# A projection product, the statistics and a reciprocal deviation set in another order during the start-up of a fused attention and feed-forward block

## The diff under test

The second product of batch 1 stands ahead of `pi_to_rows(0)` in TensorE's list, in place of eight padding transposes; the padding elsewhere is resized, and the first staging of batch 2 moves from between the output products to ahead of `logit_tokens(1)`. On ScalarE `save_w` is cut in two, and the copy of batch 1's first product follows the work on pi. On VectorE the splits of the two weights, the statistics of batches 2 and 3 and the coefficient steps of batch 1 change places. On GpSimd the reciprocal deviation of batch 2 is computed in two halves, one ahead of the bias additions and one behind `split_u(0, 0)`.

```diff
--- before.py
+++ after.py
@@ -65,7 +65,7 @@
     FIRST, LAST = -2, B + 2
     FILL = 2
     FIRST_ACT = 2
-    BEFORE_FIRST_TOKENS, BEFORE_PI, BEFORE_SPREAD, BEFORE_NEXT_SPREAD, BEFORE_STRIPS, BEFORE_TOKENS = 4, 8, 6, 5, 12, 4
+    BEFORE_FIRST_TOKENS, BEFORE_SPREAD, BEFORE_NEXT_SPREAD, BEFORE_STRIPS = 4, 2, 2, 22
 
     with ExitStack() as ctx:
         def sb(name, shape, dt=F32):
@@ -448,15 +448,17 @@
                 pool.wait_ge(stats1_ready, 2)
                 half_rstd(1, 1, ln1_stats, ln1, ln1_chain, rstd1_ready, slice(HT, TILES))
                 centre_f()
+                pool.wait_ge(second_stats_half, 2)
+                half_rstd(1, 0, ln1_stats, ln1, second_chain, second_rstd, slice(0, HT))
                 pool.wait_ge(smalls_loaded, 16 * (CH + 1))
                 pool.wait_ge(xn_ready, 2)
                 pool.wait_ge(first_xn, 2)
                 add_bias(0)
                 pool.wait_ge(xn_ready, 4)
                 add_bias(1)
+                split_u(0, 0)
                 pool.wait_ge(stats1_ready, 3)
-                half_rstd(2, 0, ln1_stats, ln1, ln1_chain, rstd1_ready)
-                split_u(0, 0)
+                half_rstd(2, 0, ln1_stats, ln1, ln1_chain, rstd1_ready, slice(HT, TILES))
                 pool.wait_ge(stats1_ready, 4)
                 half_rstd(3, 1, ln1_stats, ln1, ln1_chain, rstd1_ready)
                 pool.wait_ge(xn_ready, 6)
@@ -482,17 +484,25 @@
                 reach(act, staged, src_count)
                 nc.scalar.activation(dst, src, ACT.Copy).then_inc(done, 1)
 
-            def save_w(b, q, g):
+            def square_w(b, q, g):
 
                 h, c = divmod(g, CH)
                 cols = slice(h * HALF, (h + 1) * HALF)
-                bank = acc[:, g % 3]
                 if g == 0:
                     reach(act, u_ready, CH * (b - 1))
                 reach(act, w_done, GROUPS * b + g + 1)
-                nc.scalar.activation(w_sq[:, q, c, cols], bank, ACT.Square,
+                nc.scalar.activation(w_sq[:, q, c, cols], acc[:, g % 3], ACT.Square,
                                      accum_out=half_sq[:, q, c, h:h + 1]).then_inc(sq_ready, 1)
-                nc.scalar.activation(w_ch[:, q, c, cols], bank, ACT.Copy).then_inc(w_saved, 1)
+
+            def copy_w(b, q, g):
+
+                h, c = divmod(g, CH)
+                cols = slice(h * HALF, (h + 1) * HALF)
+                nc.scalar.activation(w_ch[:, q, c, cols], acc[:, g % 3], ACT.Copy).then_inc(w_saved, 1)
+
+            def save_w(b, q, g):
+                square_w(b, q, g)
+                copy_w(b, q, g)
 
             def u_high(b, c):
 
@@ -549,7 +559,9 @@
             def normalise(b, q, slot, h):
 
                 reach(act, xt_staged, 2 * (b - 1) + h + 1)
-                if h == 0 or (isinstance(b, int) and b == 1):
+                if b == 2 and h == 0:
+                    act.wait_ge(second_rstd, 2)
+                elif h == 0 or b in (1, 2):
                     reach(act, rstd1_ready, b + 1)
                 for t in range(h * HT, (h + 1) * HT):
                     ins = nc.scalar.activation(xn[:, t], x_tok[:, slot, t], ACT.Copy,
@@ -594,11 +606,12 @@
             act.wait_ge(xn_ready, 3)
             normalise(1, 1, 1, 1)
             exponents(0)
-            save_w(1, 1, 0)
+            square_w(1, 1, 0)
             pi_high(0)
             staged_hi(xt_staged, 4, half(xt_hi, 1), xt_hi_ready)
             save_pi_rows(0)
             own_rowsums(0)
+            copy_w(1, 1, 0)
             save_w(1, 1, 1)
             save_w(1, 1, 2)
             u_high(0, 0)
@@ -689,11 +702,14 @@
                                                in1=hi.bitcast(F32).rearrange("p c d -> p (c d)"),
                                                op0=ALU.mult, op1=ALU.subtract).then_inc(wt_lo, 1)
 
-            def split_f():
+            def split_f_hi():
 
                 dve.wait_ge(wt_staged, 3)
                 nc.vector.tensor_scalar(wf_hi[:].rearrange("p c d -> p (c d)"), spread[:, 0:512], 2.0, None,
                                         ALU.mult).then_inc(wf_hi_ready, 1)
+
+            def split_f_lo():
+
                 dve.wait_ge(wf_hi_ready, 1)
                 nc.vector.scalar_tensor_tensor(out=wf_lo[:].rearrange("p c d -> p (c d)"), in0=spread[:, 0:512],
                                                scalar=2.0, in1=wf_hi[:].bitcast(F32).rearrange("p c d -> p (c d)"),
@@ -740,8 +756,8 @@
                 ins = nc.vector.bn_stats(ln1_stats[:, slot % 2, t], x_tok[:, slot, t])
                 if t == TILES - 1:
                     ins.then_inc(stats1_ready, 1)
-                elif t == HT - 1 and isinstance(b, int) and b < 2:
-                    ins.then_inc((first_chain, second_stats_half)[b], 1)
+                elif t == HT - 1 and isinstance(b, int) and b < 3:
+                    ins.then_inc((first_chain, second_stats_half, second_stats_half)[b], 1)
 
 
             def coefficient_step(b, q, n):
@@ -951,39 +967,38 @@
                 ins = nc.vector.tensor_scalar(xn[:, t], x_tok[:, 1, t], ln1["rstd"][:, 1, t:t + 1], None, ALU.mult)
             ins.then_inc(xn_ready, 1)
             mask_temp()
-            for t in range(3):
+            for t in range(4):
                 first_stats(2, 2, t)
             for n in range(4):
                 coefficient_step(0, 0, n)
-            split_f()
+            split_f_hi()
             staged_lo(xt_hi_ready, 3, half(xt_lo, 0), half(xt_hi, 0), xt_lo_ready)
             softmax_top(0)
             softmax_shift(0)
-            weight_lo(1, wo_lo[:], wo_hi[:], spread[:, 512:1024])
+            split_f_lo()
             softmax_sum(0)
             softmax_inverse(0)
             softmax_scale(0)
-            first_stats(2, 2, 3)
+            weight_lo(1, wo_lo[:], wo_hi[:], spread[:, 512:1024])
             softmax_low(0)
             first_stats(2, 2, 4)
-            first_stats(2, 2, 5)
             staged_lo(xt_hi_ready, 4, half(xt_lo, 1), half(xt_hi, 1), xt_lo_ready)
             attention_sums(0, 0, 0)
             attention_hop(0, 0, 0)
-            first_stats(2, 2, 6)
+            first_stats(2, 2, 5)
             attention_hop(0, 0, 1)
             attention_hop(0, 0, 2)
             attention_u(0, 0, 0)
+            first_stats(2, 2, 6)
             first_stats(2, 2, 7)
+            attention_sums(0, 0, 1)
+            coefficient_step(1, 1, 0)
+            for n in range(3):
+                attention_hop(0, 1, n)
+                coefficient_step(1, 1, n + 1)
+            attention_u(0, 0, 1)
             first_stats(3, 3, 0)
-            attention_sums(0, 0, 1)
-            attention_hop(0, 1, 0)
             first_stats(3, 3, 1)
-            attention_hop(0, 1, 1)
-            attention_hop(0, 1, 2)
-            for n in range(4):
-                coefficient_step(1, 1, n)
-            attention_u(0, 0, 1)
             first_stats(3, 3, 2)
             split_u_parts(0, 1)
             first_stats(3, 3, 3)
@@ -1269,28 +1284,24 @@
             logit_tokens(0)
             project_w(1, 0)
             stage_xn(1, 1, xt_lo_ready, 3)
-
-            keep_busy(BEFORE_PI, 2)
+            project_w(1, 1)
             pi_to_rows(0)
             keep_busy(BEFORE_SPREAD, 2)
             pe.wait_ge(wt_lo, 3)
             pe.wait_ge(widen_ready, 3 + STRIPS)
             spread_pi(0, 0)
             head_totals(0)
-            project_w(1, 1)
             project_w(1, 2)
-            pe.wait_ge(w_saved, GROUPS + 1)
-            keep_busy(BEFORE_NEXT_SPREAD, 0)
-            spread_pi(0, 1)
             project_w(1, 3)
             pe.wait_ge(w_saved, GROUPS + 2)
+            keep_busy(BEFORE_NEXT_SPREAD, 1)
+            spread_pi(0, 1)
             keep_busy(BEFORE_STRIPS, 1)
             logit_strips(1, 1)
-            keep_busy(BEFORE_TOKENS, 1)
+            stage_xn(2, 0, xt_lo_ready, 4)
             logit_tokens(1)
             project_y(0, 0)
             project_y(0, 1)
-            stage_xn(2, 0, xt_lo_ready, 4)
             project_y(0, 2)
             pi_to_rows(1)
             project_y(0, 3)
```

## The program it belongs to

```python
x = x + attn(_layernorm(x), W_qkv, temp, W_out, b_out)
x = x + ffn(_layernorm(x), weight, disha)

# attn, 16 heads of 16 channels
w = (x @ W_qkv.T).reshape(B, N, h, d).transpose(0, 2, 1, 3)
norm = jnp.sqrt(jnp.sum(w * w, axis=-2, keepdims=True))
w_normed = w / jnp.maximum(norm, 1e-12)
logits = jnp.sum(w_normed * w_normed, axis=-1) * temp[None, :, :]
Pi = jax.nn.softmax(logits, axis=1)                      # over the heads
Pi_n = Pi / (jnp.sum(Pi, axis=-1, keepdims=True) + 1e-08)
dots = jnp.einsum('bhn,bhnd->bhd', Pi_n, w * w)[:, :, None, :]
out = -(w * Pi[..., None]) * (1.0 / (1.0 + dots))
out = out.transpose(0, 2, 1, 3).reshape(B, N, D) @ W_out.T + b_out

# ffn
result = jnp.einsum('bsd,od->bso', x, weight) + pooled(x) @ disha
```

## The kernel as it stood

| | |
|---|---|
| time, median of 3 | 402.73 us (402.14 to 402.77) |
| time of the profiled execution | 402.71 us |
| its span | 400.9 us |
| PE busy | 390.1 us, 97% |
| PEld busy | 356.5 us, 89% |
| DVE busy | 336.8 us, 84% |
| ACT busy | 289.5 us, 72% |
| POOL busy | 309.2 us, 77% |
| chain that ended last | PE 93%, DVE 3%, ACT 2%, issue 1% |
| granted TensorE clock, mean | 0.998 of full speed |

### Its profile

How to read it: one execution, slowest core, us unless ns; L and a number is a source line. 1 busy time by engine, 2 the same in 40 slices (tenths; PEclk the granted TensorE clock), 3 DMA queues, 4 the chain that set the end, 5 groups by cost and what they waited for, 6 DMA issues and landing times.

```text
span 400.9 us, 8348 instructions
## 1 busy us (share of the span) xinstructions
PE 390.1 (97%) x3019; PEld 356.5 (89%) x3019; DVE 336.8 (84%) x832; ACT 289.5 (72%) x641; POOL 309.2 (77%) x326
## 2 busy tenths in 40 slices
PE   8898999999999999999999999999999999999896
PEld 8676989899899989989898998989899998988895
DVE  5899988888888888988988898798889887787986
ACT  3687597795959779595977869597786969575341
POOL 2596478888797978889697888969788896945482
PEclk9999999999999999999999999999999999999999
DMA  7600020504013050502305050220505020201013
GB/s 264 226 29 2 4 102 2 210 2 185 27 79 132 2 211 1 208 4 99 114 1 212 2 210 2 108 103 2 210 2 211 0 106 3 105 2 78 29 78 133
DMA packets 6536, 35.07 MB, mean 87 GB/s; under 512 B 928, under 2 KB 1888, under 8 KB 2656
## 3 DMA queue, kind: packets, MB, share of 16 engines
q1 hardware_dynamic: 6496, 34.54, 23.1%
HBM read 17.76 MB, written 16.78 MB: 86 GB/s over the span
## 4 chain that ended last, share of the span: by engine, by line
PE 93%; DVE 3%; ACT 2%; issue 1%; POOL 0%; DVEq 0%; ACTq 0%; POOLq 0%
PE acc L1151 45%; PE acc L1140 21%; PE stage L1100 14%; PE logit L1195 4%; PE spread L1221 4%; PE spread L1100 2%; PE logit L1100 2%; PE acc L1100 1%; DVE xt_lo L684 1%; DVE ln_stats L740 1%; ACT xt_hi L483 1%; ACT xn L555 0%; PE logit L1228 0%; DVE x1t_lo L684 0%; DVE x L864 0%
## 5 line engine op out<-in xcount | busy, mean ns | idle before, releaser
L353 POOL TENSOR_TENSOR x<-x,z_scaled 128x512 f32<-128x512 f32 x60 | 77.2, 1299 | 14.1 <-ACT z_scaled L525 14.1
L340 POOL TENSOR_TENSOR u_lo<-u_ch,u_hi 128x1024 fp32r<-128x1024 f32 x29 | 69.9, 2410 | 8.5 <-ACT u_hi L501 8.5
L345 POOL TENSOR_TENSOR x_tok<-x_tok,bias 128x2048 f32<-128x2048 f32 x16 | 73.7, 4611 | 0.0
L1151 PE MATMUL acc<-wf_hi,x1t_hi 128*128 128x256 f32 x256 | 54.5, 294 | 1.6 <-DVE x1t_lo L684 1.5
L864 DVE TENSOR_TENSOR x<-x_tok,acc 128x512 f32<-128x512 f32 x64 | 42.3, 678 | 14.9 <-PE acc L1151 14.6
L1151 PE MATMUL acc<-wo_hi,u_hi 128*128 128x256 f32 x256 | 54.1, 293 | 0.4 <-ACT z_scaled L525 0.4
L371 POOL TENSOR_TENSOR ln_rstd<-ln_var,neg_half 128x8 f32<-128x8 f32 (+1 forms) x34 | 52.3, 1537 | 2.7
L483 ACT ACTIVATE x1t_hi<-stage 128x1024 fp32r<-128x1024 f32 (+1 forms) x32 | 32.1, 1002 | 30.3 <-PE stage L1100 30.3
L1151 PE MATMUL acc<-wf_hi,x1t_lo 128*128 128x256 f32 x256 | 51.6, 283 | 0.0
L1151 PE MATMUL acc<-wo_hi,u_lo 128*128 128x256 f32 x256 | 51.5, 283 | 0.0
L1151 PE MATMUL acc<-wo_lo,u_hi 128*128 128x256 f32 x256 | 51.4, 282 | 0.0
(11 more groups left out here) (117 smaller groups left out, 912.2 us busy)
## 6 DMA issues: line engine op xcount, KB each, us to landing
x_tok<-in_L_attn_x_dram SPq DMA_DIRECT2D x15, 1024.0 KB, 5.5
out_dram<-x SPq DMA_DIRECT2D x15, 1024.0 KB, 4.2
x_tok<-in_L_attn_x_dram SPq DMA_DIRECT2D x2, 512.0 KB, 5.3
out_dram<-x SPq DMA_DIRECT2D x4, 256.0 KB, 2.5
raw_q<-in_L_attn_W_qkv_dram SPq DMA_DIRECT2D x1, 256.0 KB, 4.8
raw_f<-in_L_ffn_weight_dram SPq DMA_DIRECT2D x1, 256.0 KB, 6.5
raw_o<-in_L_attn_W_out_dram SPq DMA_DIRECT2D x1, 256.0 KB, 6.8
bias<-in_L_attn_b_out_dram SPq DMA_DIRECT2D x1, 128.0 KB
```

What stands on the lines that cost most here:

```text
L340: nc.gpsimd.tensor_tensor(u_lo[:, c], u_ch[:, c], u_hi[:, c].bitcast(F32), ALU.subtract).then_inc(u_lo_ready, 1)
L345: nc.gpsimd.tensor_tensor(x_tok[:, slot], x_tok[:, slot], bias[:].unsqueeze(1).to_broadcast([P, TILES, D]), ALU.add).then_inc(biased, 1)
L353: nc.gpsimd.tensor_tensor(x1[:, q, pair], x1[:, q, pair], z_scaled[:, pair], ALU.add).then_inc(out_ready, 1)
L1151: ins = nc.tensor.matmul(acc[:, bank, j * D:(j + 1) * D], a[:, c, tok], w[:, c], start=(n == 0 and c == 0), stop=(n == 2 and c == CH - 1))
```

## Forecast, written ahead of the run

Up to about 50 us TensorE is almost always busy, partly padding, its length decided by chains across engines. Terms 0.35 - 0.35 + 0.15 sum to some +0.1 us: 402.8 us, range 402.1 to 403.5.

## Timing with the edit

New time over old: 0.9983, so close to no change.

| | before | after |
|---|---|---|
| time, median of 22 runs each | 402.72 us (401.97 to 403.47) | 401.93 us (401.56 to 402.74) |
| ratio after to before, 95% interval | | 0.9983 (0.9977 to 0.9989) |
| time of the profiled execution | 402.71 us | 401.93 us |
| its span | 400.9 us | 400.1 us |
| PE busy | 390.1 us, 97% | 388.6 us, 97% |

The kernel became faster: the medians differ by 0.79 us, the ratio stands for 0.68 us, and its interval for 0.44 to 0.93 us.

A forecast was written before the change was run, and what follows sets the result against it.

The forecast's parts named there:

- VectorE's way from the second attention sums to the second u: On VectorE, coefficient steps woven into the attention steps fill waits, gaining 0.3 to 0.4 us; second u starts near 37.2.
- a block of 0.92 us: VectorE's coefficient steps from 36.31 to 37.23 us before the change, the basis for estimating 0.3 to 0.4 us gained.
- The slip of the softmax weights' turn on TensorE: On TensorE, the weights' turn and both spreads of batch 0 come about 0.35 us later, behind the forwarded product.
- The three statistics ahead of the split of u: On VectorE, about 1.1 us replacing one statistic and 0.36 us idle; the split and first output product start 0.15 us later.
- TensorE's freed microsecond: About 1 us freed on TensorE between 40 and 47 us, almost all lost waiting for VectorE's low part of xt.
- everything behind would start where it did: After TensorE's wait to stage batch 2's second half, later work starts about as before.
- GpSimd: Slower risk: second half rstd of batch 2 at about 39.6 us; slipping a microsecond gives 403.6 us; slower chance 0.17.
- The faster outcome that the prediction named: VectorE's low part of xt comes about 0.9 us sooner, giving 401.9 us; chance of faster 0.14.

## Looking back

### Why the prediction was wrong

The prediction said 402.8 us, no change, and put 0.69 on that. The kernel became faster, 401.93 us, below the range's 402.1. The step that failed is the size of one term: VectorE's way from the second attention sums to the second u, put 0.35 us shorter, became 0.97 us shorter.

**The main cause of the gain** is that this way, from the start of the second attention sums to the start of the second u, took 3.03 us before (34.20 to 37.23) and 2.06 us after (33.79 to 35.85). The prediction had taken its 0.35 us from "a block of 0.92 us" whose steps would fill waits. Three things were in it. Weaving the coefficient steps between the attention steps was worth 0.58 us: with the steps in a block again, all else as changed, the way took 2.64 us, as operations that depend on each other start 0.18 to 0.20 us apart and those of two alternating chains 0.07 to 0.12 us. In that run the stretch from the first logit strips to the head totals of batch 1, which had gone from 25.39 to 24.96 us, was back at 25.29 us: 0.33 of its 0.43 us were lost. A statistic that stood between the first two attention steps had cost 0.22 us: they started 0.41 us apart before (35.46 and 35.87) and 0.19 us in the run with the block (35.03 and 35.22). The prediction left it out of the sum. The other 0.18 us were the first coefficient step's wait for the sum of the fourth square, which ended only just before 36.31: it started 0.26 us behind the last attention step, and 0.08 us behind it in the run with the block. The Trainium skill, in "VectorE: DVE Perf Modes", section "The DRAIN you can't avoid", says that the next operation does not start until the pipe has emptied, and that one which is not held starts earlier. The traces show the second case for the woven operations: they took 0.15 to 0.16 us each and started 0.07 to 0.12 us apart, so inside one another. The Trainium skill, in the same page's section "Rules for kernel authors", says to cut the count of chained operations and not the semaphores. Here the count stayed the same, and the order alone was worth 0.58 us.

**Why this needed the product order.** Weaving pays only if the square of the fourth projection product is early, and the prediction didn't connect the two. With the weaving alone put into the kernel before, the first coefficient step waited 0.89 us for that square, the way took 3.05 us and the stretch stayed at 25.41 us. The changed order has all four products of batch 1 done ahead of the second spread, and the last square ends at 34.6 us, before the sums end. Moving the second product ahead of the softmax weights' turn is worth 0.23 us of it: with this product alone back, the stretch was 25.19 us. The order also freed ScalarE, which the prediction did not weigh. Before, the copy of the fourth product ended at 36.76 us and GpSimd's reciprocal deviation of batch 2 at 36.73 us; only then could ScalarE scale with it (36.83 to 38.54), and the second u ended at 38.51 us. So ScalarE could not have taken an earlier u: a shorter way on VectorE needed the early product and the half-width rstd as well. After, ScalarE scales at 35.01 us and then waits 0.46 us for the second u. Both sides were run: with the reciprocal deviation in one piece again ScalarE's scaling started at 36.52 us, so the high part of a u that had started at 35.61 us came only at 38.13 us, and with ScalarE early but the steps in a block the stretch was 25.29 us. The fourth product back behind the second spread, all else as changed, was not run.

**The slip of the softmax weights' turn on TensorE**, behind the forwarded product, was forecast at 0.35 us. From the first logit strips the turn came 0.34 us later (5.17 us before, 5.51 after) and the second sums 0.28 us later: right.

**The three statistics ahead of the split of u** were forecast to cost 0.15 us net; they took 0.21 us, the difference between the gain at u (0.69) and at the split (0.48). That is near in size, but it did not reach the end: the second half of the split had waited for ScalarE before and no longer did, so the split itself became 0.20 us shorter. With the weaving alone, where the statistics moved too and the way stayed as long, VectorE's first softmax step came 17.93 us after the strips, against 17.91 before.

**TensorE's freed microsecond** was forecast to be lost in a wait for VectorE's low part of xt. It was: TensorE sat idle 0.91 us ahead of the staging of batch 2's second half. With batch 2's first staging put back between the output products, 0.87 us of work, the stretch was 24.97 us instead of 24.96. This claim held. What did not is that everything behind would start where it did: the low part itself came 0.43 us sooner.

**GpSimd** was forecast as a risk: a second half rstd (reciprocal deviation of batch 2) that ends at about 39.6 us, 0.3 us before ScalarE needs it. It ended at 38.78 us, and since everything else had come earlier it did bind: ScalarE waited 0.28 us for it, the exponents came late, and VectorE waited 0.60 us for them instead of 0.35. That took 0.25 us of the gain: VectorE's first softmax step was 0.68 us earlier, the sum of exponents 0.43 us. This path starts at the first u (31.68 us), goes by GpSimd's split of it and holds no second u, so a VectorE way that is shorter still should bring nothing by itself; no run tests that. With the rstd in one piece it is far worse: ScalarE waited 1.65 us ahead of its first scaling of batch 2, and the kernel took 403.11 us, 1.0013 of before.

**The sum again** with the measured terms, from the first logit strips: +0.28 (weights' turn) - 0.97 (sums to u) + 0.21 (statistics) = -0.48 at the split of u. The two halves of the split, no longer held up by ScalarE between them, gave 0.20 more, and the wait for the exponents took 0.25 back: -0.43 by these readings. All of it arrives at the head totals of batch 1, in the two profiles of the changed kernel against the four of the kernel before (24.96 and 24.97 us; 25.39 to 25.40 us).

**The faster outcome that the prediction named** was 401.9 us, if the low part of xt came about 0.9 us sooner. The time was met and the condition was not: from the first logit strips the low part came 0.43 us sooner, which by the same reckoning gives 402.3 us. That the two times agree is luck.

**What is shown, and what stays open.** Of the 0.79 us between the medians, with an interval of 0.44 to 0.93 us, the change's own stretch shows 0.43 us, just below that interval. The rest is not explained by it. Whole times are a blunt measure here: with batch 2's first staging put back, and a stretch as short (24.97 us), the ratio to before was 0.9992 (0.9984 to 1.0001), or 0.3 us. Two parts of the kernel with the same code in both vary from one execution to the next, by more than the stretch does. TensorE's 44 opening transposes took 6.36 to 7.94 us in four profiles of the kernel before and 6.64 and 6.91 us in two of the changed one (6.37 to 6.77 in four variants of it), and where they are late the strips start late (22.05 to 23.34 us). The steady part, from these head totals to the last ones, took 321.18 to 321.28 us before and 321.37 and 321.51 us after, which would even take 0.1 to 0.3 us of the gain back; but in the four variants it was 321.18 to 321.60 us. The medians would come out if the openings of the kernel before were longer on average by some tenths; the one at 6.36 us shows that they are not always longer. Whether there is such a difference of averages, and whether the steady part's is real, can't be said from these profiles. A forecast with the right stretch would have been 402.3 us.

### What to carry to other kernels

Two chains of small dependent operations on one engine cost far less alternating than one behind the other: price them by the distance between dependent starts, and check that each chain's inputs are there before the first step is woven in, because an in-order engine holds the other chain up as well. Work moved off TensorE brings nothing if a chain over other engines ends at the same moment; look for the next wait on that chain before counting it. Before a few tenths of a microsecond are put down to a change, compare a stretch between two fixed events inside the trace, which here repeated to 0.01 us while whole executions of one kernel spread over 1.5 us.

### What the runs showed of the hardware

The distance between starts of VectorE's small operations (1 to 4 elements in each partition, 0.15 to 0.17 us each) was 0.18 to 0.20 us for dependent ones and 0.07 to 0.12 us for alternating independent ones, so that neighbours overlap.

The opening padding of TensorE, transposes of 128 by 128, started one every 0.21 us and then, in the same execution, one every 0.11 us. That is the ratio of the two clock levels, 1.2 and 2.4 GHz, although the granted clock in the same rows says 1.00 throughout. Between executions the step came in the window from 4 to 5 us or in that from 7 to 8 us, with TensorE busy without a gap from 1.65 us on in both; the end of the 44 transposes moved by 1.58 us (6.36 and 7.94 us). The Trainium skill, "TensorE: Matmul & The Clock Gate", section "What's actually happening", says that the transition point varies by ±500 ns with where the first matmul lands. Here the step moves between executions too, but by more: about 3 us, an estimate from the two windows and from the 1.58 us, as each microsecond at the slow rate costs half a microsecond.
